# Perceiver layer on one core: context scores that wait tile by tile, and routed expert groups taken in pairs with one ring of eight weight copies

### Which function is being tuned?

```python
x = x + xattn(layernorm(x), ctx, Wq, bq, Wk, bk, Wv, bv)   # x (4,128,512), ctx (4,2048,384)
x = x + self_attn(layernorm(x), ...)                       # 16 heads, causal

def ffn(hidden, gate_w, bias_e, up_w, down_w, shared_up, shared_down):
    topk_idx, topk_w = router(x2, gate_w, bias_e)          # 4 of 16 experts
    combine = zeros((T, 16)).at[rows, topk_idx].add(topk_w)
    routed = sum over e of combine[:, e] * (relu(x2 @ up_w[e].T)**2 @ down_w[e].T)
    shared = relu(x2 @ shared_up.T)**2 @ shared_down.T
    return routed + shared
x = x + ffn(layernorm(x), ...)
```

### Which lines change?

In the cross attention TensorE waits ahead of each tile for the low part of that tile, where it waited for all three ahead of the first. In chunks 2, 3 and 4 GpSimd computes the low part of the first tile, where it computed that of the last.

In the routed experts the groups are taken in pairs. TensorE does both up products, then the transposes (rows of the next group, hidden rows of both groups, rows of the group after), then both down products of the same pair; there is no lag of two groups. The copied weights of up and down share one ring of eight places in the same memory, used in the order down of a pair, up of the next pair. The orders of the copies, activations and results on VectorE and ScalarE follow.

```diff
--- before.py
+++ after.py
@@ -247,9 +247,9 @@
         hsT = at("hsT", [P, 2, IC * P], raw_at + (NXS + 3) * D * 4)
         ys = at("ys", [P, NYS, D], qk_s_at)
 
-        NC = 4
-        up_copy = [at(f"up_copy{i}", [P, HALF], xT_at + i * HALF * 4) for i in range(NC)]
-        down_copy = [at(f"down_copy{i}", [P, HALF], (ring_at, hw_at)[i // 2] + i % 2 * HALF * 4) for i in range(NC)]
+        NC = 8
+        copy_at = [xT_at + i * HALF * 4 for i in range(4)] + [(ring_at, hw_at)[i // 2] + i % 2 * HALF * 4 for i in range(4)]
+        copies = [at(f"copy{i}", [P, HALF], copy_at[i]) for i in range(NC)]
 
         by_expert = WX[:].rearrange("p (e x) -> p e x", e=NE)
         yr = [by_expert[:, 1 + k // 2:1 + 2 * NB:2, k % 2 * D:(k % 2 + 1) * D] for k in range(TOP_K)]
@@ -442,17 +442,21 @@
                        [(WO_STEP + 1 + NCH * b, "last", b) for b in range(NB)])
         norm_no = {(kind, b): NB + i for i, (_, kind, b) in enumerate(order)}
 
-        def copy_no(g, q):
-
-            return (NQ - 1) * (g - GS) + q - 1
-
-        def place(g, q):
-            return copy_no(g, q) % NC
-
-        def last_user(g, q):
-
-            n = copy_no(g, q) - NC
-            return GS + n // (NQ - 1) if n >= 0 else None
+        PAIR, COPIED = 2, NQ - 1
+
+        def up_no(g, q):
+
+            return 2 * PAIR * COPIED * (g // PAIR - 1) + PAIR * COPIED + g % PAIR * COPIED + q - 1
+
+        def down_no(g, q):
+            return 2 * PAIR * COPIED * (g // PAIR) + g % PAIR * COPIED + q - 1
+
+        def last_user(n):
+
+            k, r = divmod(n - NC, 2 * PAIR * COPIED)
+            down = r < PAIR * COPIED
+            g = PAIR * (k if down else k + 1) + r % (PAIR * COPIED) // COPIED
+            return (down, g) if g >= GS else (down, None)
 
         block = es.enter_context(nc.Block())
 
@@ -612,8 +616,8 @@
             for b in range(1, NB):
                 inverse_root(b)
             for g in POOL_LO:
-                pool.wait_ge(cThi_ok, TC * (g + 1))
-                nc.gpsimd.tensor_tensor(cT[:, g % 2, 1, TC - 1, :], ring_T[:, g % RING_T, TC - 1, :], f32(cT[:, g % 2, 0, TC - 1, :]),
+                pool.wait_ge(cThi_ok, TC * g + 1)
+                nc.gpsimd.tensor_tensor(cT[:, g % 2, 1, 0, :], ring_T[:, g % RING_T, 0, :], f32(cT[:, g % 2, 0, 0, :]),
                                         ALU.subtract).then_inc(cTlo_pool, 1)
             def inverse_root_2(b):
                 pool.wait_ge(var2_ok, b + 1)
@@ -1005,38 +1009,47 @@
                 d = NQ * (g - GS) + NQ - 1
                 return nc.values_load(slot_expert[0:1, d:d + 1], engines=[mybir.EngineType.Activation], min_val=0, max_val=NE - 1)
 
-            def copy_up(g, expert):
-                q = NQ - 1
+            def place_free(n):
+                down, v = last_user(n)
+                if v is not None:
+                    act_e.wait_ge(ys_mm if down else hs_up, v + 1)
+
+            third = {}
+
+            def copy_up(g):
+                n = up_no(g, NQ - 1)
                 if g == GS:
                     act_e.wait_ge(up_mm, IC * NSH)
+                    act_e.wait_ge(acc_mm, NSH - 1)
                     for i in range(GS):
                         act_e.wait_ge(wx_in[i], 16 * NQ)
-                if (v := last_user(g, q)) is not None:
-                    act_e.wait_ge(hs_up, v + 1)
-                copy(up_copy[place(g, q)][:], WX[:, bass.ds(expert * (2 * HALF), HALF)]).then_inc(up_third, 1)
-
-            def copy_down(g, expert):
-                q = NQ - 1
-                if g == GS:
-                    act_e.wait_ge(acc_mm, NSH - 1)
-                if (v := last_user(g, q)) is not None:
-                    act_e.wait_ge(ys_mm, v + 1)
-                copy(down_copy[place(g, q)][:], WX[:, bass.ds(expert * (2 * HALF) + HALF, HALF)]).then_inc(down_third, 1)
+                third[g] = third_of(g)
+                place_free(n)
+                copy(copies[n % NC][:], WX[:, bass.ds(third[g] * (2 * HALF), HALF)]).then_inc(up_third, 1)
+
+            def copy_down(g):
+                n = down_no(g, NQ - 1)
+                place_free(n)
+                copy(copies[n % NC][:], WX[:, bass.ds(third.pop(g) * (2 * HALF) + HALF, HALF)]).then_inc(down_third, 1)
 
             act_e.wait_ge(idx_ok, 1)
-            third = {}
-            for g in range(NG + 2):
-                if GS <= g + 1 < NG:
-                    third[g + 1] = third_of(g + 1)
-                    copy_up(g + 1, third[g + 1])
-                if g < NG:
-                    group_hidden(g)
-                if 1 <= g <= NG:
-                    group_hidden_T(g - 1)
-                if GS <= g - 1 < NG:
-                    copy_down(g - 1, third.pop(g - 1))
-                if g >= 2:
-                    group_results(g - 2)
+            for g in range(0, NG, PAIR):
+                if g >= GS:
+                    copy_up(g + 1)
+                if g > 0:
+                    group_results(g - 1)
+                group_hidden(g)
+                if g >= GS:
+                    copy_down(g)
+                group_hidden(g + 1)
+                group_hidden_T(g)
+                group_hidden_T(g + 1)
+                if g >= GS:
+                    copy_down(g + 1)
+                if GS <= g + 2 < NG:
+                    copy_up(g + 2)
+                group_results(g)
+            group_results(NG - 1)
 
 
         @block.vector
@@ -1353,9 +1366,10 @@
                 if (b := batch_at(step, WO_STEP)) is not None:
                     attended_lo(b)
                 if 1 < step < G:
-                    chunk_lo(step, 0)
+                    if step not in POOL_LO:
+                        chunk_lo(step, 0)
                     chunk_lo(step, 1)
-                    if step < U_STEP and step not in POOL_LO:
+                    if step < U_STEP:
                         chunk_lo(step, 2)
                 if (b := batch_at(step, POST + 1)) is not None:
                     cross_added(b)
@@ -1497,21 +1511,30 @@
                     slot_expert[0:1, d:d + NQ - 2], engines=[mybir.EngineType.DVE], min_val=0, max_val=NE - 1)
                 return values
 
-            def copy_up(g, q, expert):
-                if g == GS and q == 1:
+            def place_free(n):
+                down, v = last_user(n)
+                if v is not None:
+                    dve.wait_ge(ys_mm if down else hs_up, v + 1)
+
+            middle = {}
+
+            def copies_up(g):
+                if g == GS:
                     dve.wait_ge(up_mm, IC * NSH)
                     for i in range(GS):
                         dve.wait_ge(wx_in[i], 16 * NQ)
-                if (v := last_user(g, q)) is not None:
-                    dve.wait_ge(hs_up, v + 1)
-                V_.tensor_copy(up_copy[place(g, q)][:], WX[:, bass.ds(expert * (2 * HALF), HALF)]).then_inc(up_copied, 1)
-
-            def copy_down(g, q, expert):
-                if g == GS and q == 1:
-                    dve.wait_ge(acc_mm, NSH - 1)
-                if (v := last_user(g, q)) is not None:
-                    dve.wait_ge(ys_mm, v + 1)
-                V_.tensor_copy(down_copy[place(g, q)][:], WX[:, bass.ds(expert * (2 * HALF) + HALF, HALF)]).then_inc(down_copied, 1)
+                middle[g] = middle_of(g)
+                for q in (1, 2):
+                    n = up_no(g, q)
+                    place_free(n)
+                    V_.tensor_copy(copies[n % NC][:], WX[:, bass.ds(middle[g][q - 1] * (2 * HALF), HALF)]).then_inc(up_copied, 1)
+
+            def copies_down(g):
+                values = middle.pop(g)
+                for q in (1, 2):
+                    n = down_no(g, q)
+                    place_free(n)
+                    V_.tensor_copy(copies[n % NC][:], WX[:, bass.ds(values[q - 1] * (2 * HALF) + HALF, HALF)]).then_inc(down_copied, 1)
 
             group_rows(0)
             group_rows(1)
@@ -1535,22 +1558,23 @@
                 V_.scalar_tensor_tensor(out=ys_l[i][:], in0=bank[B_Y[g % 2]][:], scalar=s_cw[:, g:g + 1],
                                         in1=f32(ys_h[:, g % NYS, :]), op0=ALU.mult, op1=ALU.subtract).then_inc(ylo_ok, 1)
 
-            middle = {}
-            for g in range(NG + 2):
-                if GS <= g - 2:
-                    copy_down(g - 2, 2, middle.pop(g - 2)[1])
-                if GS <= g - 1 < NG:
-                    copy_down(g - 1, 1, middle[g - 1][0])
-                if g in (NG - 1, NG):
-                    results_lo(g - 3)
-                if GS <= g + 1 < NG:
-                    middle[g + 1] = middle_of(g + 1)
-                    copy_up(g + 1, 1, middle[g + 1][0])
-                    copy_up(g + 1, 2, middle[g + 1][1])
-                if NG - NL <= g + 1 < NG:
-                    tokens_of(g + 1)
-                if g + 2 < NG:
-                    group_rows(g + 2)
+            for g in range(0, NG, PAIR):
+                if g >= GS:
+                    copies_down(g)
+                    copies_down(g + 1)
+                if g + 2 == NG:
```

(51 more changed lines are left out.)

### What did one profiled run look like?

One profiled execution on the slowest core, in us unless ns is written; L12 is line 12 of the kernel. 1 busy time (PEld: TensorE's weight loads), 2 busy tenths in 40 slices (PEclk: granted clock), 3 DMA queues, 4 the chain that ended last, 5 costly groups with the idle time before them and its releaser, 6 DMA issues.

```text
span 353.7 us, 7041 instructions
## 1 busy us (share of the span) xinstructions
PE 336.4 (95%) x2554; PEld 235.2 (67%) x2554; DVE 240.7 (68%) x475; ACT 189.4 (54%) x428; POOL 95.6 (27%) x114
## 2 busy tenths in 40 slices
PE   6999889999999999999899899999999999999996
PEld 4998656677777766767789789787544444444344
DVE  2875869665489728748975469980547777778486
ACT  2356666533577476565777454402246777777520
POOL 3600310000001311226575140004457544432000
PEclk9899999999999999999899999999999999999999
DMA  6984398985333227118023470799835633321663
GB/s 232 400 336 165 139 396 356 418 290 216 120 126 111 92 90 259 69 39 348 0 89 124 149 267 16 294 380 391 341 110 184 196 120 120 121 92 61 238 268 119
DMA packets 17185, 69.70 MB, mean 197 GB/s; under 512 B 2816, under 2 KB 3328, under 8 KB 14592
## 3 DMA queue, kind: packets, MB, share of 16 engines
q1 hardware_dynamic: 12768, 56.93, 43.0%
q0 software_dynamic: 3520, 11.54, 9.4%
q10 hardware_dynamic: 864, 0.79, 0.7%
HBM read 61.91 MB, written 7.34 MB: 196 GB/s over the span
## 4 chain that ended last, share of the span: by engine, by line
PE 76%; DVE 12%; ACT 6%; issue 3%; DMA 2%; POOL 0%; ACTq 0%; DVEq 0%
PE bank L2075 10%; PE bank L2043 10%; PE bank L1582 8%; PE bank L1898 8%; PE bank L1584 8%; PE bank L1583 8%; PE bank L2012 3%; PE bank L1791 2%; PE bank L2054 2%; PE bank L2086 2%; DMA raw<-in_wkT 2%; DVE cT L1283 2%; PE bank L1748 2%; PE bank L1843 2%; PE bank L1589 1%
## 5 line engine op out<-in xcount | busy, mean ns | idle before, releaser
L1898 PE MATMUL bank<-ring,wT 128*128 128x384 f32 x128 | 44.0, 487 | 0.7 <-ACT wT L894 0.7
L2075 PE MATMUL bank<-WX,hsT 128*32 128x512 f32 (+1 forms) x128 | 38.2, 598 | 0.0
L2043 PE MATMUL bank<-WX,xsT 128*32 128x256 f32 (+1 forms) x256 | 37.9, 380 | 0.0
L1283 DVE TENSOR_TENSOR cT<-ring_T,cT 128x512 fp32r<-128x512 f32 x45 | 31.0, 732 | 6.7 <-ACT cT L752 6.7
L1898 PEld LDWEIGHTS bank<-ring,wT 128*128 128x128 f32 x128 | 23.6, 190 | 14.2 <-ACT wT L894 0.9
L2043 PEld LDWEIGHTS bank<-WX,xsT 128*32 128x32 f32 x256 | 17.9, 110 | 21.0 <-issue 10.7
L1514 DVE COPY down_copy<-WX 128x1024 f32 x32 | 21.0, 695 | 15.8 <-PE bank L2075 15.8
L2075 PE MATMUL bank<-down_copy,hsT 128*32 128x512 f32 x192 | 30.7, 598 | 0.0
L752 ACT CAST cT<-ring_T 128x512 fp32r<-128x512 f32 x48 | 27.0, 619 | 6.5 <-PE bank L1584 6.3
L2043 PE MATMUL bank<-up_copy,xsT 128*32 128x256 f32 x384 | 30.4, 379 | 0.0
L688 POOL DMA_INDIRECT xs<-x_rows,from_row x20 | 20.0, 1001 | 37.1 <-DVE to_row L1237 25.2
(11 more groups left out here) (296 smaller groups left out, 892.3 us busy)
## 6 DMA issues: line engine op xcount, KB each, us to landing
WX<-in_experts SPq DMA_DIRECT2D x16, 1024.0 KB, 7.0
ring_T<-in_ctxT SPq DMA_DIRECT2D x16, 768.0 KB, 6.8
ring<-in_ctx SPq DMA_DIRECT2D x16, 768.0 KB, 5.0
WX<-y_rows SPq DMA_DIRECT2D x4, 1024.0 KB, 9.4
raw<-in_experts SPq DMA_DIRECT2D x3, 1024.0 KB, 4.8
raw<-in_wqT SPq DMA_DIRECT2D x4, 256.0 KB, 5.6
res<-in_x SPq DMA_DIRECT2D x4, 256.0 KB, 7.8
raw<-in_woT SPq DMA_DIRECT2D x1, 1024.0 KB, 4.9
```

Source lines behind the costliest of these rows:

```text
L1283: V_.tensor_tensor(cT[:, g % 2, 1, t, :], ring_T[:, g % RING_T, t, :], f32(cT[:, g % 2, 0, t, :]), ALU.subtract).then_inc(cTlo_ok, 1)
L1898: last = mm(bank[B_O][:, 0:TD], wT[:, g % 2, k * P:(k + 1) * P], ring[:, g % RING, k, :], start=(c == 0 and k == 0), stop=(c == NCH - 1 an ...
L2043: last = mm(bank[B_H[g % 2]][q * SLOT:(q + 1) * SLOT, 0:IC * P], xsT[:, g % 2, c * P + q * SLOT:c * P + (q + 1) * SLOT], w, start=c == 0, ...
L2075: last = mm(bank[B_Y[g % 2]][q * SLOT:(q + 1) * SLOT, :], hsT[:, g % 2, m * P + q * SLOT:m * P + (q + 1) * SLOT], w, start=m == 0, stop=m ...
```

### What were the times without the change?

| | us |
|---|---|
| median of 3 runs | 355.23 (354.63 to 355.56) |
| the profiled execution: time, span | 355.39, 353.7 |
| TensorE busy | 336.4 (95% of the span) |
| VectorE, ScalarE, GpSimd busy | 240.7 (68%), 189.4 (54%), 95.6 (27%) |
| TensorE on the chain that ended last | 76% of the span |
| copy of a 128x1024 weight half: VectorE L1507, ScalarE L1016, each | 0.70, 1.05 |
| ScalarE's activation of a group (L987) and its square (L993), each | 0.38, 0.38 |
| TensorE busy from 248 to 257 and from 257 to 324 us | 9.00 of 9.00, 67.00 of 67.00 |
| TensorE busy from 33 to 50 us | 13.89 of 17.00 |

### Did it help?

New time over old: 0.9953, so close to no change.

The changed kernel took 353.44 us (median of 20 runs, 352.04 to 354.80), the kernel before 355.25 us (20 runs, 354.25 to 355.64). The ratio is 0.9953 with a 95% interval of 0.9939 to 0.9967: 1.8 us faster, within the predicted range of 350.2 to 355.0 and 1.4 us above the predicted 352.0. The profiled execution took 352.65 us, so it lies 0.8 us under the median; the granted clock was 0.995 in it, and 0.985 to 0.987 in the seven slowest of the 20 runs (354.11 to 354.80 us).

The account below looks back on a forecast made before the run. TensorE was taken to set the end nearly everywhere, never idling from 248 to 324 us. The terms summed as 355.2 - 1.8 - 2.9 + 1.3 + 0.2 = 352.0 us, range 350.2 to 355.0.

Parts of the forecast that it names:

- Context scores: Ahead of the scores of three chunks: most of 2.4 us of TensorE idle should go, counted as 1.8 us gained.
- Switching between full and 32-row products: Expert groups: entering transposes costs 0.14 us, leaving 0.12, once per pair instead of per group; 2.9 us gained.
- Waits within a pair: Between a pair's up and down products: ScalarE's activation, square and copy fit by order; 0.2 us lost in all.
- Tail: Kernel end: VectorE's additions start later against the last down product, so VectorE ends the kernel; 1.3 us lost.
- The strongest way to the other side: In eight pairs with copies, a 1.05 us ScalarE copy slips onto TensorE's path: about 360.4 us; slower had chance 0.09.

### Why was the prediction right in its direction and 1.4 us too low?

The kernel went from 355.25 to 353.44 us, a ratio of 0.9953 (0.9939 to 0.9967). The main cause is that TensorE's context scores no longer wait for the low parts of all three tiles of a chunk: with that part of the change alone the kernel took 353.36 us against 355.11 beside it, 1.75 us less. The expert groups in pairs with the ring of eight copies alone brought 0.8 us (354.33 us), as register loads on TensorE's queue took back 1.9 of the 3.4 us that the pairs save there, and the tail another 0.9.

**Context scores: right.** The forecast was that most of the 2.4 us of TensorE idle ahead of three chunks goes, as TensorE waits for each tile by itself and GpSimd computes the first tile's low part in place of the last's, and that 1.8 us reach the end. In the profile 0.2 us of waits ahead of the scores were left, 0.6 us came back one step later, ahead of the first transposes, which wait for ScalarE's exponentials, and 1.75 us were measured with this part alone. GpSimd needs longer for a low part than VectorE (1.29 to 1.55 us against 0.68), but it can begin as soon as ScalarE has rounded the first tile, while TensorE is still at the chunk before. What the wait by tile brings without the move of GpSimd's tile, and the move without the wait, was not measured.

**Switching between full and 32-row products: right, and a little under-sized.** The experts' products work with weight tiles of 128x32 (one slot of 32 rows each), the transposes and the shared block with tiles of 128x128. The forecast took 0.14 us for going into transposes from such a product and 0.12 for going back, once per pair in place of once per group, 2.9 us. The cleanest look at it is the changed kernel without register loads on TensorE: from the first up product to the last down product 87.64 us against 91.05, so 3.4 us. The forecast was short in the count: on the two chains TensorE goes into full products 22 times before and 10 times in that run, and back 23 and 11 times, twelve switches fewer each way and not ten. The transposes became 1.8 us shorter in sum and the 32-row products 1.6 us, about 0.15 and 0.13 us for a switch. The Trainium skill, "TensorEngine Tiling (Array Packing)", section Key Properties, says that changing the tiling mode drains TensorE; the rows agree, with 0.59 us for four transposes behind a product of the other kind and 0.44 behind one of their own.

**Waits within a pair: the step that failed.** The prediction had 0.2 us lost in all within the pairs, and looked only at ScalarE's chain (activation, square, copy) for them; the runs show 1.9 us. ScalarE's chain did fit: no wait for ScalarE, VectorE or the copies is on TensorE's path in the groups. What it passed over is on TensorE's own queue. Before, each group's expert number was loaded into a register alone; now two such loads stand back to back behind the second up product. From the first up to the last down product the changed kernel took 89.51 us, and 87.64 without any loads and with constants for the expert numbers, 1.9 us less. They are seen in the chain as "issue" pieces of 0.09 to 0.37 us, 1.2 us in sum, and as slightly longer pieces around them, 0.7 us. Of the 1.9 us, 1.2 are the price of loads that stand back to back, as parting them gave these back; the other 0.7 belong to the loads as such or to the addresses known only at run time, which the runs don't separate. Three runs show that the loads make the gaps: parted by one up product the stretch took 88.34 us and the kernel 351.22 us; with none there was no gap; and the kernel before, with its loads put back to back and its order kept, got gaps of 0.09 to 0.35 us that it had not had and took 355.81 us against 354.83 (a ratio of 1.0024, 1.0001 to 1.0046). Why the gaps differ from pair to pair was not found. The Trainium skill, "DMA: Bandwidth & Descriptors", section Latency and other measured facts, gives a floor of about 600 ns for a `tensor_load`; if the register loads here are such loads, two would take an estimated 1.2 us. No run here shows that they are, or how long one takes, only the part that the queued matmuls leave bare.

**Tail: right in kind, over-sized.** VectorE was to end the kernel instead of TensorE, for 1.3 us. It does, for 0.7: from the end of the last down product to the last addition 12.41 us against 11.74 before, and 11.73 again when two of its eight additions of routed rows were left out. The size was a guess without a row. The additions of routed rows start once group 18's result is there, and the down products of groups 18 and 19 now end 1.72 us apart, where it was 3.77 with a shared block between them. Of these 2.05 us ScalarE gives back 1.08, as it hands over group 18's result at once, where before a copy of 1.05 us stood ahead of it. So the additions start 0.97 us later against the end of the last down product (1.28 us ahead of it before, 0.31 now). From there to the last addition VectorE needs 12.72 us in place of 13.02, most of the difference being the 0.22 us for which it had waited for TensorE; that leaves the 0.7. Another 0.2 us lie between the last addition and the end of the span, unexplained.

**What the sum doesn't hold: the clock.** The terms as the profiles show them (context scores -1.8, switching -3.4, loads +1.9, tail +0.7, behind the last addition +0.2) give -2.4 us. About 0.4 us more of the profiled difference come from the clock, whose granted value fell to 0.90 and 0.88 of 2.4 GHz in the two stretches of 8 us from 160 to 176 us in the profiled execution before, that is for a part of them to 1.2 GHz, and not in the one after, though TensorE had been busy for 29.5 and 29.6 of the 32 us ahead of them in the two (first score product to first up product 215.18 us before, 214.81 us in a run with the same scores at full clock there). That makes -2.8 us, 353.7 to 350.9. The medians differ by only 1.8 us. In a run of nearly the same kernel the granted clock was 0.69 and 0.89 from 164 to 172 us and 0.97 from 176 to 240 us, and 2.0 us were lost ahead of the experts. Seven of the 20 runs of the changed kernel had a mean granted clock of 0.985 to 0.987 and took 354.1 to 354.8 us, against 352.0 to 354.0 for the others. Of 36 executions of the kernel before beside the experiments, 35 had 0.990 to 1.000, and one 0.985, the slowest with 357.21 us. So the changed kernel seems to lose more to the clock, but these runs stood on different occasions, and no run here shows why it would. Nor is the clock all of the scatter: six runs of the changed kernel with a mean of 1.00 lie from 352.04 to 353.97 us.

**The 1.4 us, added up.** Against the forecast the waits within a pair are 1.7 us more, the tail 0.6 less, the time behind the last addition 0.2 more and the switching 0.5 better: 0.8 us. The other 0.6 us lie between the terms of the profiles and the medians, in clock and scatter, and stay unexplained one by one. The errors of the terms partly cancel, and that the forecast came so near is in part luck.

**The strongest way to the other side** was a ScalarE copy of 1.05 us on TensorE's path in each of eight pairs, 360.4 us. It happened in none: TensorE waited for no copy inside the groups.

### What carries over to other kernels?

When work is regrouped, follow everything that moves on the bottleneck's own queue, register loads for run-time addresses too: two in a row left gaps of 0.1 to 0.4 us in most pairs, where the kernel before, with one load behind each up product, had none, and parting them by one product of 1.7 us gave back 1.2 us in the profile. Where an engine waits for several inputs at once, look whether it can start with the first; here a slower helper engine delivered that one early, and the two steps together gave 1.75 us. Bunching the last products of a loop also bunches what follows them; read which engine then ends the kernel.

### What did the runs show of the hardware beyond that?

VectorE's subtractions of two arrays take longer while GpSimd subtracts (timeline of the changed kernel, start us, us):

```profile
36.27 1.29 POOL L620 TENSOR_TENSOR cT<-ring_T,cT 128x512 fp32r<-128x512 f32 x1 [17.95 <-ACT cT L756]
...
37.43 1.29 DVE L1296 TENSOR_TENSOR cT<-ring_T,cT 128x512 fp32r<-128x512 f32 x2
...
39.51 1.29 POOL L620 TENSOR_TENSOR cT<-ring_T,cT 128x512 fp32r<-128x512 f32 x1 [1.96 <-ACT cT L756]
39.98 1.97 DVE L1296 TENSOR_TENSOR cT<-ring_T,cT 128x512 fp32r<-128x512 f32 x2 [0.47 <-ACT cT L756]
```

The first two of VectorE hardly overlap with GpSimd's (0.13 us) and take 1.29 us; the next two start 0.82 us before GpSimd ends and take 1.97. The Trainium skill, "SBUF — State Buffer", section Terms, says that VectorE and GpSimd share a port pair which one holds for a whole instruction while the other is blocked. The trace agrees roughly: the 0.68 us more are close to the 0.82 us of overlap.

The kernel before shows what this cost where TensorE waited:

```profile
37.27 1.29 POOL L616 TENSOR_TENSOR cT<-ring_T,cT 128x512 fp32r<-128x512 f32 x1 [19.09 <-ACT cT L752]
...
37.40 2.32 DVE L1283 TENSOR_TENSOR cT<-ring_T,cT 128x512 fp32r<-128x512 f32 x2
...
39.77 0.50 PE L1582 MATMUL bank<-cT,qk_h 128*128 128x512 f32 x1 [1.08 <-DVE cT L1283]
```

GpSimd's and VectorE's parts ran at the same time, VectorE took 2.32 us in place of 1.29, and TensorE waited 1.08 us for it. So about 1.0 us of the 2.4 us of idle time is, by this reading, the overlap with GpSimd at one chunk alone. With the low part of the first tile on GpSimd the overlap became shorter and fell where TensorE didn't need VectorE's parts yet. No run tested this apart from the wait by tile.
